# One core, attention and expert layers: three banks for row scores, one for the attention output, and VectorE's norm work at other units

## What was changed

The third bank of `s_ps` is taken from `oT`, which becomes a single bank. The row scores of a unit now wait for the maxima of three units before; the first weighting of a group waits for the copy of the group before. The row sums for the masks (`ln_masks`, `small_mask`) move from units 40, 41 and 43 of one iteration to units 8, 9 and 11 of the next. The row sums for the mean move from units 1 and 2 to 11 and 12, and the rest of the norm behind them. On GpSimd `small_mask` and `small_mean` both stand ahead of the first scatter and `second(i + 2, 0)`, and the parts 2 and 3 are cut ahead of the variance. The routing steps of every fourth iteration start at unit 15 instead of 4. ScalarE's square moves from unit 9 to 16. `AT_SECOND`, `AT_K` and `AT_COPY` stay.

```diff
--- before.py
+++ after.py
...
-        s_ps = [ps(f"s_ps{i}", [P, S]) for i in range(2)]
+        s_ps = [ps(f"s_ps{i}", [P, S]) for i in range(3)]
         st_ps = [ps(f"st_ps{i}", [P, S]) for i in range(2)]
         misc = [ps(f"misc{i}", [P, 512]) for i in range(2)]
-        oT = [ps(f"oT{i}", [P, 512]) for i in range(2)]
+        oT = ps("oT", [P, 512])
...
         AT_K = (10, 11, 15, 17)
-        AT_MASK = 13
+        AT_MASK = 15
         AT_V = (26, 27, 31, 32)
...
         AT_RELU = 4
-        AT_SQUARE, AT_SQUARE_FIRST = 9, 12
-        AT_SPLIT, AT_BIASES, AT_VALUES, AT_ROUTER = (3, 5, 15, 21), 19, 22, 29
+        AT_SQUARE = 16
+        AT_SPLIT, AT_BIASES, AT_VALUES, AT_ROUTER = (13, 15, 21, 26), 24, 27, 33
         AT_NORMALISE = (23, 29, 40, 5)
...
         AT_SECOND = (12, 14, 19, 22)
-        AT_V_OUT = (26, 28, 31, 33)
-        AT_MEAN, AT_CENTRE, AT_VAR = (1, 2), 4, (13, 14)
-        AT_R0, AT_R1, AT_RD, AT_QUOT, AT_BITS = 18, 20, 23, 25, 27
-        AT_MASKS = (40, 41, 43)
+        AT_V_OUT, AT_V_OUT_FIRST = (26, 28, 31, 33), (21, 22, 24, 26)
+        AT_MASKS = (8, 9, 11)
+        AT_MEAN, AT_CENTRE, AT_VAR = (11, 12), 14, (19, 20)
+        AT_R0, AT_R1, AT_RD, AT_QUOT, AT_BITS = 23, 25, 28, 30, 32
...
-        AT_BEST = (4, 6, 9, 10, 12, 16)
+        AT_BEST = (15, 18, 19, 20, 24, 27)
         AT_RANK = 36
...
                 one = mine[0] if len(mine) == 1 else None
-                if norm:
-                    small_mean(i + 3)
...
+                if project:
+                    small_mask(i + 2)
+                if norm:
+                    small_mean(i + 3)
                 if one is not None:
...
                     third(i + 2, 1)
+                    second(i + 2, 2)
+                    second(i + 2, 3)
+                    third(i + 2, 2)
                 if norm:
...
                 if project:
-                    second(i + 2, 2)
+                    third(i + 2, 3)
                 if norm:
                     small_step(i + 3)
-                if project:
-                    second(i + 2, 3)
-                    third(i + 2, 2)
+                if one is not None:
+                    scatter(one, [2])
                 if norm:
                     small_root(i + 3)
-                if one is not None:
-                    scatter(one, [2])
-                if project:
-                    third(i + 2, 3)
-                if norm:
                     small_parts(i + 3)
...
                     scatter(one, [3])
-                if norm:
-                    small_mask(i + 3)
...
                 await_(act, o_ps, GROUPS * b + g - 1)
-                fn(oTs[:, g % 2], oT[g % 2][:], ACT.Copy).then_inc(ot_copied, 1)
+                fn(oTs[:, g % 2], oT[:], ACT.Copy).then_inc(ot_copied, 1)
...
                         copy_neg(i + 1, 0)
-                    if s == (AT_SQUARE_FIRST if i == -2 else AT_SQUARE) and norm:
+                    if s == AT_SQUARE and norm:
                         await_(act, a_ready, i + 4)
...
                 await_(dve, s_scored, NU * b + u + 1)
-                vec.tensor_reduce(mx[:, q, h:h + heads], unit_view(s_ps[u % 2], heads, keys), AX_X, ALU.max
+                vec.tensor_reduce(mx[:, q, h:h + heads], unit_view(s_ps[(NU * b + u) % 3], heads, keys), AX_X, ALU.max
                                   ).then_inc(s_max, 2)
...
                                 x_low(i + 2, c)
-                            ln_masks_end(i + 2)
                         if i > -2 and s in AT_X_LOW:
                             x_low(i + 2, AT_X_LOW.index(s))
-                        if s in AT_V_OUT:
-                            values_out(i + 2, AT_V_OUT.index(s))
+                        if s in AT_MASKS[:2]:
+                            ln_masks(i + 2, AT_MASKS.index(s))
+                        if s == AT_MASKS[2]:
+                            ln_masks_end(i + 2)
+                        if s in (AT_V_OUT_FIRST if i == -2 else AT_V_OUT):
+                            values_out(i + 2, (AT_V_OUT_FIRST if i == -2 else AT_V_OUT).index(s))
                     if maxima and s in (NU2 - 1, NU - 1):
...
                                 ln_rest(i + 3)
-                        if s in AT_MASKS[:2]:
-                            ln_masks(i + 3, AT_MASKS.index(s))
-                        if s == AT_MASKS[2] and i > -3:
-                            ln_masks_end(i + 3)
                     if i == -3:
...
                     await_(pe, aug_loaded[u // NU2], 16 * AUG_DMAS * (b + 1))
-                await_(pe, s_max, 2 * NU * b + 2 * (u - 1))
+                await_(pe, s_max, 2 * (NU * b + u - 2))
                 q, h0, heads, keys = s_units[u]
-                v = unit_view(s_ps[u % 2], heads, keys)
+                v = unit_view(s_ps[(NU * b + u) % 3], heads, keys)
                 for n in range(heads):
...
                 if j == 0:
-                    await_(pe, ot_copied, GROUPS * b + g - 1)
+                    await_(pe, ot_copied, GROUPS * b + g)
                 for n in range(GH):
-                    last = mm(oT[g % 2][32 * n:32 * (n + 1), P * j:S], v_aug[par][:, j, GH * g + n],
+                    last = mm(oT[32 * n:32 * (n + 1), P * j:S], v_aug[par][:, j, GH * g + n],
                               pT[:, j % 2, n, 0:S - P * j], start=j == 0, stop=j == NT - 1,
```

## The computation

```python
xn = layernorm(x)
# attention: 16 heads of 16, causal mask, row mask; then a second norm with gamma and beta
Q, K, V = (relu(xn @ W + b) for W, b in ((Wq, bq), (Wk, bk), (Wv, bv)))
scores = where(causal & key_mask, Q K^T / sqrt(16), NEG)
att = norm(softmax(scores) * query_mask @ V + xn) * gamma + beta
# experts: top 2 of 8 by the router, softmax of the two logits, plus one shared expert
logits = xn @ router_w.T + experts_bias
ffn = sum_e cw[e] * (silu(xn @ w1[e]) * (xn @ w3[e])) @ w2[e] + (silu(xn @ sw1) * (xn @ sw3)) @ sw2
out = x + att + ffn
```

## Baseline

| | |
|---|---|
| time, median of 3 runs | 2035.38 us (2034.4 to 2040.11) |
| the profiled execution | 2040.55 us, its span 2038.8 us |
| PE (TensorE matmul) busy | 1856.3 us, 91% |
| DVE (VectorE) busy | 1283.6 us, 63% |
| POOL (GpSimd) busy | 1178.8 us, 58% |
| ACT (ScalarE) busy | 1125.2 us, 55% |
| mean granted TensorE clock | 0.975 of full speed |
| in 606 to 674 us, of 68 us: PE, DVE, ACT, POOL busy | 61.37, 46.49, 42.93, 45.59 us |
| the same in 470 to 538 us | 58.27, 55.60, 38.93, 38.45 us |

### Profiler output for the unedited kernel

One profiled execution on the slowest core, in us unless ns is written; L12 is line 12 of the kernel. 1 busy time (PEld: TensorE's weight loads), 2 busy tenths in 40 slices (PEclk: granted clock), 3 DMA queues, 4 the chain that ended last, 5 costly groups with the idle time before them and its releaser, 6 DMA issues. The chain is left out here.

```text
span 2038.8 us, 37586 instructions
## 1 busy us (share of the span) xinstructions
PE 1856.3 (91%) x13238; PEld 1360.8 (67%) x13238; DVE 1283.6 (63%) x2479; ACT 1125.2 (55%) x2114; POOL 1178.8 (58%) x1436
## 2 busy tenths in 40 slices
PE   2589999998899899998969999999999999999998
PEld 2345555554555555554448888888888888888887
DVE  6767787678777776767335565655546553366666
ACT  5246556565565556665646666666666665333332
POOL 4355457665565775652436776777777664444443
PEclk9789999999999999999979999999999999999999
DMA  3756666676577757657545665666666555345443
GB/s 91 127 99 116 101 117 142 139 145 128 125 143 132 148 130 142 127 131 164 172 150 186 218 202 192 203 195 226 197 208 201 192 184 162 124 149 152 151 146 107
DMA packets 235393, 314.03 MB, mean 154 GB/s; under 512 B 18986, under 2 KB 200372, under 8 KB 229044
## 3 DMA queue, kind: packets, MB, share of 16 engines
q1 hardware_dynamic: 222964, 278.63, 54.2%
q0 software_dynamic: 12288, 33.57, 5.8%
HBM read 211.43 MB, written 100.70 MB: 153 GB/s over the span
## 5 line engine op out<-in xcount | busy, mean ns | idle before, releaser
L579 ACT ACTIVATE pT<-st_ps 128x512 f32<-128x512 f32 (+1 forms) x704 | 381.5, 556 | 348.3 <-PE st_ps L1117 306.4
L1795 PE MATMUL gu<-xc,w_up_h 128*128 128x512 f32 x1760 | 550.8, 394 | 18.8 <-POOL w_up_l L1496 16.0
L841 DVE TENSOR_REDUCE mx<-s_ps 128x1 f32<-128x512 f32 (+3 forms) x704 | 434.8, 637 | 196.3 <-PE s_ps L1096 189.9
L1795 PEld LDWEIGHTS gu<-xc,w_up_h 128*128 128x128 f32 x1760 | 325.6, 189 | 96.9 <-issue 17.5
L1795 PE MATMUL gu<-xc,w_up_l 128*128 128x512 f32 x880 | 344.2, 391 | 0.0
L1094 PE MATMUL s_ps<-k_aug,q_aug 97*128 97x512 bf16 (+3 forms) x1024 | 284.0, 310 | 62.2 <-DVE mx L841 57.0
L1674 DVE TENSOR_TENSOR hf<-sil,gu 128x512 f32<-128x512 f32 x220 | 151.3, 688 | 278.1 <-ACT sil L1593 278.1
L1496 POOL TENSOR_TENSOR w_up_l<-w_raw,w_up_h 128x512 fp32r<-128x512 f32 x160 | 203.9, 1295 | 210.3 <-ACT w_up_h L1588 210.3
L1115 PE MATMUL st_ps<-q_aug,k_aug 99*128 99x512 bf16 (+3 forms) x1024 | 277.7, 304 | 20.4 <-ACT pT L579 19.6
L1676 DVE TENSOR_TENSOR hid_l<-hf,hid_h 128x512 fp32r<-128x512 f32 x220 | 176.3, 801 | 153.5 <-ACT hid_h L1595 153.5
L1809 PE MATMUL yp<-w_dn_h,hid_h 128*128 128x256 f32 x880 | 253.5, 288 | 3.0 <-DVE hid_l L1676 3.0
(11 more groups left out here) (214 smaller groups left out, 3386.2 us busy)
## 6 DMA issues: line engine op xcount, KB each, us to landing
w_raw<-in_L_ffn_w_dram SPq DMA_DIRECT2D x117, 512.0 KB, 6.0
part_scr<-parts SPq DMA_DIRECT2D x64, 384.0 KB, 5.9
q_aug<-part_scr SPq DMA_DIRECT2D x192, 128.0 KB
k_aug<-part_scr SPq DMA_DIRECT2D x192, 128.0 KB
xr<-expert_rows SPq DMA_DIRECT2D x39, 512.0 KB, 3.9
expert_results<-yo SPq DMA_DIRECT2D x39, 512.0 KB, 3.3
x_sb<-in_L_attn_x_dram SPq DMA_DIRECT2D x16, 512.0 KB, 4.7
layernorm_rows<-xn SPq DMA_DIRECT2D x16, 512.0 KB
```

What stands on the lines that cost most here:

```text
L579: fn(pT[:, j % 2, h:h + heads, 0:w], unit_view(st_ps[u % 2], heads, w), ACT.Exp).then_inc(exp_done, 1)
L841: vec.tensor_reduce(mx[:, q, h:h + heads], unit_view(s_ps[u % 2], heads, keys), AX_X, ALU.max).then_inc(s_max, 2)
L1795: last = mm(gu[m % 2][:, a], w_up[wpar][x][:, a, c, P * m:P * (m + 1)], xc[par][:, y, c], start=k == 0, stop=k == 3 * NC - 1)
```

## A guess before measuring

The prediction took TensorE to set the pace in the attention, at about 57 us an iteration. Some 50 us of waits saved less 42 us of new wait gave 8 us gained: 2027 us, between 2002 and 2052.

## Timing with the edit

The kernel now needs 1.2% more time.

The changed kernel takes 2060.74 us (median of 7 runs, 2056.92 to 2069.44) where the kernel before took 2036.67 us in the same series: 24.1 us more, a ratio of 1.0123 with a 95% interval of 1.0104 to 1.0142. The span of the profiled execution is 2059.4 us.

The account below looks back on a forecast made before the run.

Parts of the forecast that it names:

- The new wait: Attention, unit 12: ScalarE waits for GpSimd's first remainder, behind fold and scatter; 3.2 us lost in 13 or so iterations, 42 us.
- The 5 us of longer waiting on ScalarE: Attention, unit 12: the first remainder is there at about 555.1 us instead of 550.1, so ScalarE stands 5 us longer.
- TensorE's two units of lead: Attention: TensorE may run two units ahead of ScalarE, which hides perhaps 1.5 to 2 us of its longer wait.
- Some 50 of the 63 us of waits go: Attention: of TensorE's 46.5 us waiting for maxima and 16.6 us at the transposes, some 50 us are saved.
- The single accumulator costs nothing: Attention: one bank of `oT` adds no wait, as its copy stands two units ahead of the next group's first weighting.
- No other term: Whole kernel: the forecast summed only the 50 us of waits saved and the 42 us lost, 8 us gained.
- The strongest way to the other side: Attention: nothing of ScalarE's 5 us is hidden, 65 us lost against 50 won, time 2050 us.
- The prologue and the expert layers unchanged: Outside the attention: the prologue and the expert layers were taken as unchanged.

## Looking back

### Why the prediction was wrong

The main cause of the 24.1 us is the new order on GpSimd. The remainder that ScalarE needs at unit 12 stands behind a fold, which now waits for a row sum of VectorE at the same unit, and behind a scatter, which the fold holds back. ScalarE waits 5.8 us there instead of 0.6, and TensorE stops for 4.5 us. With the two remainders put first, and nothing else altered, the time fell by 44.9 us, to 20.8 below the kernel before. The second cause is GpSimd's quotient beside the routing's slots: moving the slots away from it gave 13.9 us, a part of which the kernel before paid as well.

- *The new wait costs 3.2 us in each of about 13 iterations, 42 us.* The mechanism held, and the sum came near: 44.9 us measured. That it came so near is partly luck, as the parts differ and make up for one another. The 5 us of longer waiting on ScalarE were right (5.2), and TensorE's two units of lead hid 1.3 us of the 5.8, not 1.5 to 2: one stop is 4.5 us, not 3.2. Ten iterations, not 13, have a stop of 4.5 us or more, and an eleventh has one of 2.6: 50 us of stops. TensorE's stop also brought the clock down to half behind it, which the prediction left out: iterations stood at 0.94 and 0.97 of full speed that had been at 1.00, and those that do not route are at 1.00 or 0.97 with the remainders first. In these eleven iterations the two kernels differ by 39.8 us, of which 26.0 are idle time of TensorE and 13.8 longer busy time. The other way, other waits of TensorE grew with the remainders first: it waited 19.4 us for VectorE at the `misc` banks instead of 4.3. With the scatter alone put behind the remainders 24.7 of the 44.9 us came back; the other 20.2 are the fold's.
- *Some 50 of the 63 us of waits go.* This is the first step that failed, the term with the largest error. The waits for maxima and at the transposes did fall, from 63.1 to about 20 us (16.0 and 3.6). But waits removed are not time saved: with the banks alone the waits for maxima fell by 30.2 us, 17.6 of them came back at the transposes, and the time fell by 12.5. With both faults of the change counted off (44.9 and 13.9 from the 24.1 above), the rest of it is worth 34.7 us, not 50. This is a sum of two separate runs, and at most this much, as neither fault was wholly new; the kernel with both mended was not run.
- *The single accumulator costs nothing.* It held: 2.6 us of waits for its copy, and the kernel with the banks alone is faster.
- *No other term.* This is the second step that failed: 14 us were left out. The change moved GpSimd's quotient, 13 us long, from just before unit 39, where it met the first instruction of the routing's slots, to over it; VectorE computes these slots every fourth iteration. Two of VectorE's instructions took 2.09 and 1.50 us instead of 0.29 and 0.18, and TensorE waited 3.4 us instead of 1.7. With the slots moved to the next iteration the time fell by 13.9 us. Both engines' rows were in the trace before, and so was a product of VectorE that GpSimd's remainders held for 3.94 us; I priced the moves by the engine that they left and did not lay them over what stands where they arrive.
- *The strongest way to the other side was nothing hidden of the 5 us, 2050 us.* The side was right and the way only in part: 1.3 us were hidden. The sum of the terms as measured is -34.7 + 44.9 + 13.9 = 24.1 us, by construction of the first; with the predicted -50 it would have been +9, so of the 32 us by which the prediction missed 15 are the gain, 14 the slots, and 3 the wait.
- *The prologue and the expert layers unchanged.* Not quite: the fourth unit of iteration 0 is reached at 121.47 us instead of 125.35, and of the 25.7 us by which that of iteration 14 comes later (967.34 instead of 941.68) the span shows 20.6. So the profiles show 3.9 us gained ahead of the middle of the attention and 5.1 behind it, in one execution of each kernel. Neither was taken apart.

The routing steps themselves, moved from units 4 to 16 to 15 to 27, are not a cause: back at their old units the kernel took 2065.23 us, no less than the changed one.

### What to carry to other kernels

When a piece of side work moves, follow each engine's instruction order from it: what stands behind it now, who waits for that, and at which unit. Here a fold of 1.5 us with a late input, put ahead of a scatter and of a remainder that ScalarE needed at once, cost more than a third bank gave: 44.9 us came back when the remainder went first. Then lay the moved work over the other engines' rows at its new place, also in the rare iterations. And price a saved wait by what comes next: the third bank was worth 12.5 us alone and 25.2 in the kernel with the norm work moved.

### What the runs showed of the hardware

VectorE's work in SBUF can be held until GpSimd's running instruction ends, and it then shows as a long instruction, not as a wait. A product of two SBUF tiles took 2.09 us instead of 0.29 and ended 0.15 us behind a GpSimd instruction; a cast took 1.50 instead of 0.18 and ended 0.04 us behind the next; moved away from them, they took 0.29 and 0.18, and the one that still met the quotient took 1.25 and ended 0.15 us behind it. The hold can outlast one instruction: in the kernel before, a product stood through three of GpSimd's, back to back, and ended 0.16 us behind the last:

```profile
486.13 3.94 DVE L890 TENSOR_TENSOR scan<-scan,countdown 128x128 f32<-128x128 f32 x1
```

```profile
486.51 2.28 POOL L424 TENSOR_TENSOR r<-qf,parts 128x512 f32<-128x512 f32 x2
488.75 1.16 POOL L430 TENSOR_TENSOR parts<-r,parts 128x512 bf16<-128x512 f32 x1
```

The sums between the slots' products (0.29 us) and the maxima out of PSUM were not stretched. The Trainium skill (SBUF — State Buffer, Who interferes with whom) states that VectorE and GpSimd share one pair of ports, which is locked for a whole instruction, that a VectorE instruction with two SBUF inputs contends with a GpSimd instruction that reads SBUF, that a cast can contend, and that reductions never do; the trace agrees for each of the three kinds.

TensorE's stops of 4.5 us were followed by stretches at half clock, 4 us at 0.50 in one window. The kernel with the remainders first, whose stops for exponentials stayed at 1 us, kept 1.00 in six of the nine iterations between 3 and 13 that do not route, and 0.97 in the others; its two that route, with waits for maxima of 3.1 and 3.4 us, stood at 0.90 and 0.92.
